# A graph layer on eight cores: transposed coefficients of the first group computed directly, and two output tiles seeded with x

**Profile.** One profiled execution on the slowest core, in us unless ns is written; L12 is line 12 of the kernel. 1 busy time (PEld: TensorE's weight loads), 2 busy tenths in 40 slices (PEclk: granted clock), 3 DMA queues, 4 the chain that ended last, 5 costly groups with the idle time before them and its releaser, 6 DMA issues.

```text
span 105.6 us, 1730 instructions; the slowest of 8 cores (103.1 to 105.6 us)
## 1 busy us (share of the span) xinstructions
PE 97.8 (93%) x478; PEld 82.9 (79%) x478; DVE 68.0 (64%) x140; ACT 46.4 (44%) x91; POOL 17.9 (17%) x55
## 2 busy tenths in 40 slices
PE   5999999999999999999999499999999999999910
PEld 5986888888889888888888298888888888889900
DVE  1334997799770977862425873793239899886880
ACT  2604352987543842222209042832227064856280
POOL 5000002000001000074000000018000133754440
PEclk9999999999999999999999999999999999999995
DMA  1879999999918200000600000000300002052225
GB/s 28 200 164 283 305 326 328 294 237 275 328 36 321 79 0 6 0 0 2 94 5 0 0 0 0 6 0 2 89 11 3 0 0 99 7 201 99 99 99 199
DMA packets 7160, 11.15 MB, mean 106 GB/s; under 512 B 1392, under 2 KB 2160, under 8 KB 7152
## 3 DMA queue, kind: packets, MB, share of 16 engines
q1 hardware_dynamic: 6720, 10.66, 34.6%
q10 hardware_dynamic: 432, 0.39, 1.1%
HBM read 8.95 MB, written 2.11 MB: 105 GB/s over the span
## 4 chain that ended last, share of the span: by engine, by line
PE 62%; DMA 12%; DVE 10%; issue 5%; ACT 3%; POOL 2%; SPq 1%; POOLq 1%; DVEq 0%; ACTq 0%
PE ring L472 18%; PE ring L373 8%; PE ring L390 8%; DMA stage<-wT_grav 6%; PE gram L521 6%; PE gram L390 5%; PE ring L409 5%; DMA spread<-cols_dram 5%; PE ring L501 3%; PE aux L390 3%; PE cross_T L390 3%; PE ring L438 3%; DVE sym L816 2%; DMA cols_dram<-cols 1%; DVE stage L887 1%
## 5 line engine op out<-in xcount | busy, mean ns | idle before, releaser
L777 DVE TENSOR_TENSOR w_lo<-ring,w_hi 128x512 fp32r<-128x512 f32 (+1 forms) x12 | 8.0, 667 | 8.7 <-ACT w_hi L606 8.5
L472 PE MATMUL ring<-w_hi,hT_hi 128*128 128x512 f32 (+1 forms) x36 | 13.2, 368 | 0.0
L472 PE MATMUL ring<-w_lo,hT_hi 128*128 128x512 f32 (+1 forms) x36 | 13.2, 367 | 0.0
L472 PE MATMUL ring<-w_hi,hT_lo 128*128 128x512 f32 (+1 forms) x36 | 13.2, 366 | 0.0
L390 PE MATMUL ring<-hT_hi,w_hi 128*128 128x512 f32 x32 | 12.6, 392 | 0.0
L781 DVE TENSOR_TENSOR w_lo<-stage,w_hi 128x512 fp32r<-128x512 f32 x16 | 10.6, 686 | 3.0 <-ACT w_hi L598 3.0
L390 PE MATMUL ring<-hT_lo,w_hi 128*128 128x512 f32 x32 | 12.5, 390 | 0.0
L390 PE MATMUL ring<-hT_hi,w_lo 128*128 128x512 f32 x32 | 12.5, 390 | 0.0
L606 ACT ACTIVATE zT<-ring 128x512 fp32r<-128x512 f32 x12 | 7.1, 598 | 11.0 <-PE ring L390 8.8
L606 ACT ACTIVATE w_hi<-ring 128x512 fp32r<-128x512 f32 (+1 forms) x12 | 6.9, 578 | 10.8 <-PE ring L472 6.2
L777 DVE TENSOR_TENSOR zT<-ring,zT 128x512 fp32r<-128x512 f32 x12 | 8.2, 690 | 4.6 <-ACT zT L606 4.5
(11 more groups left out here) (139 smaller groups left out, 190.9 us busy)
## 6 DMA issues: line engine op xcount, KB each, us to landing
stage<-x SPq DMA_DIRECT2D x2, 1024.0 KB, 10.7
stage<-xT SPq DMA_DIRECT2D x7, 256.0 KB, 8.5
out<-stage SPq DMA_DIRECT2D x7, 256.0 KB, 2.1
stage<-wT_grav SPq DMA_DIRECT2D x4, 256.0 KB, 8.1
stage<-w_v SPq DMA_DIRECT2D x4, 256.0 KB, 5.9
stage<-wT_o SPq DMA_DIRECT2D x4, 256.0 KB, 8.0
stage<-wT_lang SPq DMA_DIRECT2D x3, 256.0 KB, 7.9
spread<-cols_dram SPq DMA_DIRECT2D x4, 128.0 KB, 3.2
```

Of the source, the lines that this page charges most:

```text
L472: last = pe.matmul(bank(name), a[g][:, c, tile], b[:, c, cols_], start=(c == 0 and n == 0), stop=(c == DC - 1 and n == 2))
L777: dve.tensor_tensor(dst, bank(name), hi_part.bitcast(F32), ALU.subtract).then_inc(ring_drained, 1)
```

**Old kernel.**

| what | value |
|---|---|
| median of 3 runs | 107.17 us |
| time of the profiled execution | 107.42 us |
| its span, slowest core (core 4) | 105.6 us |
| TensorE busy on core 4 | 97.8 us, 93% |
| VectorE, ScalarE, GpSimd busy on core 4 | 68.0, 46.4, 17.9 us |
| matmul of 128x512 columns, one | 366 to 392 ns |

**Reference program.**

```python
z_l = einsum('bnd,ed->bne', h, W_lang)
z_g = einsum('bnd,ed->bne', h, W_grav)
v = einsum('bnd,ed->bne', h, W_V)
zn = z_l / maximum(norm(z_l, axis=-1, keepdims=True), EPS)
A_l = maximum(einsum('bnd,bmd->bnm', zn, zn), 0.0) * not_eye
sq = sum(z_g * z_g, axis=-1, keepdims=True)
d2 = maximum(sq + swapaxes(sq, -1, -2) - 2.0 * einsum('bnd,bmd->bnm', z_g, z_g), 0.0)
A_g = exp(-d2 / (2.0 * sigma * sigma)) * not_eye
K_l = row_stochastic(A_l, adj)      # A * adj, then each row divided by its sum
K_g = row_stochastic(A_g, adj)
K = w_l * K_l + (1.0 - w_l) * K_g   # w_l = sigmoid(gate_logit)
out = einsum('bnd,ed->bne', einsum('bnm,bmd->bnd', K, v), W_O)
result = layernorm(x + out)
```

**Modification.**

- Group 0's transposed K is no longer made by TensorE. GpSimd builds the transposed attention (the Gram products are symmetric) with a transposed mask from a new input `adj_T`, VectorE's row factors go to DRAM and come back spread along the rows (`spread_factors`), and VectorE multiplies and adds right behind `c_part(3)`. The transposes, `combine` and `k_part` of group 0 are gone; group 1 keeps them.
- `z_part(1, GRAV, 2)` moves ahead of the exponentials on ScalarE and ahead of `gravity(0)` on VectorE; the row sums and factors become a function of their own (`factors`) behind `z_part(1, GRAV, 3)`.
- ScalarE copies the x rows of `out` (1, 2) and of the first half of (1, 3) into the two Gram banks once these have been read. Their `out` products accumulate onto them; `residual(1, 2)` on VectorE and the two x-row products of that half on TensorE are gone, and statistics and normalisation of (1, 2) read PSUM.
- The last 256 columns of `v` are copied, and multiplied, in two pieces of 128.

```diff
+    LAST_PIECES = (slice(0, P), slice(P, HALF))
...
+    SEEDED = {("out", 1, TILES - 2): 1, ("out", 1, TILES - 1, 0): 2}
...
+                 ("out", 1, TILES - 2): gram_banks[:, 0, :], ("out", 1, TILES - 1, 0): gram_banks[:, 1, :]}
+        ring_jobs = [name for name in order if name not in SPARE]
+        SLOT = {name: i for i, name in enumerate(ring_jobs)}
...
-        def slot_of(job):
-
-            return job if job < RING else job - len(SPARE)
-
-        def job_in(slot):
-            return slot if slot < RING else slot + len(SPARE)
+        def freed_by(name):
+
+            return JOB[ring_jobs[SLOT[name] - RING]] + 1
 
         def bank(name):
 
-            b = SPARE[name] if name in SPARE else ring[slot_of(JOB[name]) % RING]
+            b = SPARE[name] if name in SPARE else ring[SLOT[name] % RING]
...
+            def spread_factors():
+
+                sp.wait_ge(factor_ready, 2)
+                sp.dma_start(factor_dram, factor[:, :, :].rearrange("p t w -> p (t w)")).then_inc(factor_stored, 16)
+                sp.wait_ge(factor_stored, 16)
+                for a in range(2):
+                    rows_a = slice(a * N, (a + 1) * N)
+                    sp.dma_start(factor_spread[rows_a, :, :, :].rearrange("p n t w -> p (n t w)"),
+                                 factor_dram[rows_a, :].rearrange("n c -> (n c)").partition_broadcast(N)
+                                 ).then_inc(factor_loaded, 16)
+
             spread_cols(0)
+            spread_factors()
...
+            def transposed_lang():
+
+                pool.wait_ge(sym_ready, 4)
+                pool.wait_ge(mask_ready, 2)
+                pool.tensor_scalar(lang_T[:, :, :], sym[:, :, LANG, :], 0.0, None, ALU.max).then_inc(lang_T_ready, 1)
+                pool.wait_ge(lang_T_ready, 1)
+                pool.tensor_tensor(att_T[:, :, LANG, :], lang_T[:, :, :], over_tiles(mask_T),
+                                   ALU.mult).then_inc(lang_T_ready, 1)
+                pool.wait_ge(lang_T_ready, 2)
+                pool.wait_ge(cols_ready, 3)
+                pool.tensor_tensor(att_T[:, :, LANG, :], att_T[:, :, LANG, :],
+                                   cols[:, :, LANG:LANG + 1].to_broadcast([P, TILES, N]),
+                                   ALU.mult).then_inc(lang_T_ready, 1)
+
+            def transposed_grav():
+
+                pool.wait_ge(exp_ready, TILES)
+                pool.wait_ge(grav_ready, 1)
+                pool.tensor_scalar(grav_T[:, :, :], expd[:, :, :], 1.0, None, ALU.min).then_inc(grav_T_ready, 1)
+                pool.wait_ge(grav_T_ready, 1)
+                pool.tensor_tensor(att_T[:, :, GRAV, :], grav_T[:, :, :], over_tiles(mask_T),
+                                   ALU.mult).then_inc(grav_T_ready, 1)
...
             def residual(name):
 
                 take(name)
-                cols_ = columns_of(name)
                 pe.wait_ge(last_rows_hi_ready, 1)
                 pe.wait_ge(last_rows_lo_ready, 1)
                 for n, part in enumerate((last_rows_hi, last_rows_lo)):
-                    pe.matmul(bank(name), ident_r[:, :], part[:, cols_], start=(n == 0), stop=False,
+                    pe.matmul(bank(name), ident_r[:, :], part, start=(n == 0), stop=False,
                               skip_group_check=True)
...
             def last_out_job():
 
                 name = ("out", *LAST, 1)
                 pe.wait_ge(last_kT_ready, 1)
-                pe.wait_ge(hi_written, HI_COUNT["v", *LAST, 1])
-                pe.matmul(bank(name), last_kT[:, :], last_v[:, :], start=False, stop=True,
-                          skip_group_check=True).then_inc(ring_filled, 1)
+                for i, piece in enumerate(LAST_PIECES):
+                    pe.wait_ge(hi_written, HI_COUNT["v", *LAST, 1] + i)
+                    last = pe.matmul(bank(name)[:, piece], last_kT[:, :], last_v[:, piece], start=False, stop=True,
+                                     skip_group_check=True)
+                last.then_inc(ring_filled, 1)
 
...
             grams(1, GRAV)
             c_job(1)
             cross_transposes(1)
-            k_transposes(0)
             c_job(2)
...
-            residual(("out", 1, 3, 0))
             residual(("out", 1, 3, 1))
             out_job(("out", 1, 3, 0))
             last_out_job()
...
+            def last_v_pieces():
+                name = ("v", *LAST, 1)
+                act.wait_ge(ring_filled, JOB[name] + 1)
+                for piece in LAST_PIECES:
+                    act.activation(last_v[:, piece], bank(name)[:, piece], ACT.Copy).then_inc(hi_written, 1)
...
+                if g > 0:
+                    act.wait_ge(grav_T_ready, 2)
+                    act.wait_ge(grav_ready, g)
...
+            def direct_kT_part():
+
+                act.wait_ge(kT_ready, 1)
+                for a in range(2):
+                    act.activation(own(kT_hi, a, slice(0, TILES)), kT_own[a * N:(a + 1) * N, :, :],
+                                   ACT.Copy).then_inc(kT_hi_ready, 1)
...
+            def seed(name):
+
+                _, g, t = name[:3]
+                act.wait_ge(rows_loaded[g], 16)
+                act.wait_ge(gram_read, GROUPS * 4)
+                act.activation(bank(name), rows[g][:, t, columns_of(name)], ACT.Copy).then_inc(seeded, 1)
...
-                act.activation(rows[g][:, t, :], rows[g][:, t, :], ACT.Identity, bias=shift[:, i:i + 1],
+                summed = bank(("out", g, t)) if ("out", g, t) in SEEDED else rows[g][:, t, :]
+                act.activation(rows[g][:, t, :], summed, ACT.Identity, bias=shift[:, i:i + 1],
                                scale=rstd[:, i:i + 1]).then_inc(out_ready[g], 1)
...
+            z_part(1, GRAV, 2)
             exps(0)
-            z_part(1, GRAV, 2)
             z_part(1, GRAV, 3)
-            k_part(0)
             c_part(0)
             cross_copies(1, GRAV)
             c_part(1)
-            kT_part(0)
+            seed(("out", 1, 2))
+            seed(("out", 1, 3, 0))
             last_rows_part()
...
             c_part(3)
+            direct_kT_part()
             v_part(("v", 0, 0))
             v_part(("v", 0, 1))
             exps(1)
             v_part(("v", 0, 2))
...
-            hi(("v", 1, 3, 1), last_v[:, :])
+            last_v_pieces()
...
+            def direct_kT():
+
+                dve.wait_ge(factor_loaded, 32)
+                dve.wait_ge(lang_T_ready, 3)
+                dve.wait_ge(grav_T_ready, 2)
+                dve.tensor_tensor(flat(att_T[:, :, :, :]), flat(att_T[:, :, :, :]),
+                                  factor_spread[:, :, :, :].rearrange("p n t w -> p (t w) n"),
+                                  ALU.mult).then_inc(scaled_T_ready, 1)
+                dve.wait_ge(scaled_T_ready, 1)
+                dve.tensor_tensor(kT_own[:, :, :], att_T[:, :, LANG, :], att_T[:, :, GRAV, :],
+                                  ALU.add).then_inc(kT_ready, 1)
+
+            def direct_kT_part():
+
+                for a in range(2):
+                    dve.wait_ge(kT_hi_ready, a + 1)
+                    dve.tensor_tensor(own(kT_lo, a, slice(0, TILES)), kT_own[a * N:(a + 1) * N, :, :],
+                                      own(kT_hi, a, slice(0, TILES)).bitcast(F32),
+                                      ALU.subtract).then_inc(kT_lo_ready, 1)
+
...
-                dve.wait_ge(ring_drained, JOB["out", g, t] + 1)
-                dve.bn_stats(stats[:, g * TILES + t, 0, :], rows[g][:, t, :]).then_inc(stats_ready, 1)
+                name = ("out", g, t)
+                dve.wait_ge(ring_filled if name in SEEDED else ring_drained, JOB[name] + 1)
+                summed = bank(name) if name in SEEDED else rows[g][:, t, :]
...
+            z_part(1, GRAV, 2)
             gravity(0)
-            z_part(1, GRAV, 2)
             z_part(1, GRAV, 3)
-            combine(0)
-            k_part(0)
+            factors(0)
...
             c_part(3)
+            direct_kT()
+            direct_kT_part()
...
             distances(1)
             residual(0, 0)
             statistics(0, 0)
             gravity(1)
+            factors(1)
             aggregate(0, 0)
             v_part(("v", 0, 2))
-            combine(1)
+            combine()
             residual(0, 1)
-            k_part(1)
+            k_part()
             v_part(("v", 0, 3))
             statistics(0, 1)
...
-            residual(1, 2)
             statistics(1, 2)
```

More of the change, by code:

```diff
@@ L17, with adj_resnorm @@
 LANG, GRAV, VAL, OUT = range(4)
-def adj_resnorm(nc, x, xT, wT_lang, wT_grav, w_v, wT_o, adj, gate_logit, log_sigma, out):
+def adj_resnorm(nc, x, xT, wT_lang, wT_grav, w_v, wT_o, adj, adj_T, gate_logit, log_sigma, out):
     GRAPHS, N, D = x.shape
@@ L59, in adj_resnorm @@
         SPARE = {("z", 0, GRAV, 0): aux[:, :], ("z", 0, GRAV, 1): cross_T[:, :, :].rearrange("p t n -> p (t n)"),
-                 ("z", 0, GRAV, 2): gram_banks[:, 0, :], ("z", 0, GRAV, 3): gram_banks[:, 1, :]}
```

(97 more changed lines are left out.)

1 line of the change is left out of this document (removed).

**Predicted.** TensorE was taken to bound the kernel wherever the change acts. For the slowest core, 0.3 (break) + 0.45 (transposes) + 0.3 (end) = 1.05 us, so 107.17 becomes about 106.1 us, range 104.8 to 107.2.

**Effect.** The changed kernel took 106.55 us (median of 22 runs, 104.89 to 117.79), the kernel before beside it 107.34 us (22 runs). The ratios in this document are of undisturbed executions alone, which leaves few of some kernels (9 of the 22 runs of the changed one), so the mean over all runs is given beside them. Over all runs but those above 112 us it is 106.97 us before (48 runs, all that were taken of the kernel before in the experiments) and 106.12 us after (21 runs), a gain of 0.85 us; against the 21 such runs of the kernel before that were taken beside the changed one (107.11 us) it is 1.00 us.

A forecast was written before the change was run, and what follows sets the result against it.

The forecast's parts named there:

- The break: TensorE's 1.51 us wait on core 4 before group 1's Gram products closes; slowest core gains only 0.3 us.
- The transposes: Group 0's transposes leave TensorE's queue, which saves every core 0.45 us.
- just in time: VectorE's and ScalarE's steps for group 0's transposed K end near 75 us, soon enough for the first `out`.
- The new spread of the factors: Factors ready near 60 us; their store and a spread of 5.13 us land near 67.
- The end: A VectorE addition of 0.66 us goes, but the last statistics also need late products; only about 0.3 us counted.
- the strongest way to a slower kernel: VectorE's strided multiplication makes the first `out` wait 1 to 2 us for K's remainder; about 107.5 us, no separate chance.

**Why the prediction was right, and where its steps missed.**

It said that the kernel would gain about 1 us and stay within 2%, at 106.1 us in a range of 104.8 to 107.2. The measured 106.55 us lies in the range. The median fell by 0.79 us and the mean by 0.85, and the ratio of 0.9874 would be 1.35 us on the forecast's base of 107.17. The direction and the size held. Not all of that is merit: two terms of the sum were too large, one was too small and one source was missing, and these errors came near to cancelling, which is luck.

**The main cause.** The largest part of the gain is the new order of VectorE's and ScalarE's queues around group 0's gravity: alone it took 0.50 of the 0.85 us off the mean time. TensorE's Gram products of group 1 wait for two remainders on VectorE. Before, these stood behind the distances, the exponentials, the row sums and the factors, all of which wait for a DMA that spreads a column over the rows. When that spread landed late, TensorE stopped: 1.51 us on one core of the profile. With only the new order in the kernel before, the time ratio was 0.9948 (0.9908 to 0.9988), while the time from a core's first Gram product to the end of VectorE's last instruction (its fixed length from here on) stayed at 70.14 or 70.15 us.

That the late spread stopped TensorE, and that the new order removes the stop, is shown. With the spread delayed on purpose by one small transfer, the old order broke on all eight cores and lost 1.66 us up to VectorE's last instruction (median of the cores); the new order broke on two and lost 0.07 us. In the whole time the old order lost 2.34 us by that delay and the changed kernel still 0.91, nearly all of it behind VectorE's last instruction. And with everything of the change but the order, a core whose distances began 23.28 us after its first Gram product had TensorE idle for 1.27 us, where in the changed kernel one that began them at 23.44 had no break.

How much of the gain the order makes is less firm. All of the change without it took 0.34 us off the mean, and its ratio, 0.9889 (0.9819 to 0.9959), is from three runs; the difference between 0.50 and 0.34 lies within the noise.

**The break, predicted at 0.3 us, was mis-sized: the new order alone gave 0.50.** The reasoning was that the break would go on one core, and two others at 105.0 and 105.3 us would take over as the slowest. In that one execution they would have. But those two were long for another reason: their first Gram product came at 32.2 and 32.5 us, where the others had it at 30.2 to 31.1. The metric is drawn anew in each execution: a late spread may hit any core, and add to a late start. Nor was core 4 the only one hit: core 5 waited 0.38 us for its spread, and its fixed length was 0.28 us longer. In kernels with the old order and no added delay 114 of 672 cores (the kernel before, with the direct K alone, with the seeds alone, and with both) took 104.5 us or more, with the new order 21 of 264. What is left with the new order is at least in part late starts: the one such core in a profile without the added delay had its first Gram product at 32.59 us and no break.

**The transposes, predicted at 0.45 us, gave 0.29.** Group 0's transposes left TensorE's queue in full, but the step that the directly computed K would be there "just in time" failed: about 0.17 us came back at the first `out`. VectorE's strided multiplication took 1.13 us, and the remainder of the transposed K was ready only as TensorE reached for it. Core 1 after the change, timelines of VectorE and of TensorE's weight loads:

```profile
71.05 1.13 DVE L950 TENSOR_TENSOR att_T<-att_T,factor_spread 128x512 f32<-128x512 f32 x1
72.28 0.42 DVE L954 TENSOR_TENSOR kT_own<-att_T 128x256 f32<-128x256 f32 x1
73.32 0.42 DVE L961 TENSOR_TENSOR kT_lo<-kT_own,kT_hi 64x256 fp32r<-64x256 f32 x1 [0.61 <-ACT kT_hi L698]
74.14 0.42 DVE L961 TENSOR_TENSOR kT_lo<-kT_own,kT_hi 64x256 fp32r<-64x256 f32 x1 [0.40 <-issue]
```
```profile
74.47 0.19 PEld L525 LDWEIGHTS ring<-w_hi,hT_lo 128*128 128x128 f32 x1
74.97 0.19 PEld L554 LDWEIGHTS ring<-w_hi,kT_hi 128*128 128x128 f32 x1 [0.32 <-issue]
```

The remainder ends at 74.56, and the weight load that waits for it begins at 74.97, 0.41 us later; without a wait it would have begun near 74.69, with the product before it. The third product of that `out` waits for the remainder of `v`, which stands behind K's on VectorE and ended at 75.28; its load began 0.11 us later, and that product came 0.24 us behind the second, as usual, so that wait cost next to nothing. The forecast had put the end of these steps near 75 and called that enough, without the 0.41 us. The new spread of the factors was harmless: on this core it was issued by 61.9 us and took at most 3.1 us to land, long ahead of its use at 71.05. On core 5 it took up to 5.5 us, which is near 67 and still ahead. The 0.29 hold with the new order only. With the old order and the direct K, GpSimd's mask product meets VectorE's last operation on the factors (0.38 us in place of 0.17), the remainders come later, and about 0.1 us of it is lost: the direct K alone shortened the fixed length by 0.12 to 0.21 us.

**The end, predicted at 0.3 us, gave 0.10.** The x rows copied ahead into two banks (the seeds) took a VectorE addition off the end, and the last `v` copy was cut in two pieces. From the start of the last full `v` job in the chain to VectorE's end a core took 10.56 us before and 10.46 after, and with the seeds and pieces alone also 10.46. The dropped addition of 0.66 us only turned VectorE's work into waiting. The timeline of VectorE, core 5 after the change:

```profile
97.24 0.15 DVE L1018 TENSOR_SCALAR var_eps<-moments 128x1 f32<-128x1 f32 x1 [0.18 <-DVE moments L1011]
97.86 0.43 DVE L1003 BATCH_NORM_STATS2 stats<-gram 128x6 f32<-128x256 f32 x1 [0.46 <-PE gram L554]
98.47 0.43 DVE L1003 BATCH_NORM_STATS2 stats<-ring 128x6 f32<-128x256 f32 x1 [0.18 <-PE ring L564]
99.07 0.21 DVE L1011 BATCH_NORM_AGGREGATE moments<-stats 128x2 f32<-128x12 f32 x1 [0.17 <-ACT stats L729]
```

Before, the statistics of both halves ran back to back, one group of 0.85 us. Now each of them waits for TensorE's last products (0.46 and 0.18 us), as the forecast had feared; it had still left three times what there was.

**A part outside the spans was not forecast.** The time less the slowest span fell from 1.86 to 1.58 us in the mean. It was 1.97 us with the order alone, 1.80 with the seeds alone, 1.68 with the direct K alone and 1.59 with direct K and seeds together. So 0.28 of the 0.85 us lies where no trace looks. It came with the direct K, but it need not be the direct K that makes it: the kernel before with one small transfer added had 1.64 us, against 1.91 in the runs beside it. What this time is made of, and why it changes, is not known.

Put together: the mean time fell by 0.85 us; 0.58 of it is the slowest core's span (105.11 and 104.53 us) and 0.28 lies outside. Of the 0.58, the fixed length gives 0.38 less 0.08 for the store, and the rest, 0.28, is what is left for avoided breaks and chance. The new order alone took 0.62 us off the slowest span and added 0.11 outside it, so the parts and the whole agree only roughly; each ratio has an interval of some 0.5% to either side.

The forecast named as the strongest way to a slower kernel a first `out` that waits 1 to 2 us for K. That was the right place, at about a tenth of the size.

**What to carry to other kernels.**

Where one in-order queue serves both the work that keeps the bottleneck engine going and work that waits for a DMA, put the former ahead of everything that the DMA holds up, even where the profile of an undisturbed core shows no wait: the metric of eight cores is set by whichever core draws the late transfer. Of a value that is ready just as it is needed, ask also how long the consumer takes to go on behind it (0.41 us for the first `out` here, 0.11 for its third product). An addition taken from an engine near the end is worth only the distance to the next thing that its successor waits for: here 0.10 of 0.66 us.

**What the runs showed of the hardware.**

- The landing of each half of group 0's spread (128 KB) took 2.8 to 3.2 us on six cores of the kernel before and up to 5.1 us on core 4, with no other transfer of that core under way. VectorE's reduction with one input just ahead of it overlapped the same product and was not slowed (0.68 us). The Trainium skill, "SBUF — State Buffer", section "Terms", says that VectorE and GpSimd share one pair of ports by an exclusive lock held for the whole instruction; the trace agrees for the operation with two inputs.
- Idle time of TensorE can cost more than its length. With the spread delayed in the kernel before, core 5's TensorE was idle for 2.06 us, then ran at a granted clock of 0.50 (1.2 GHz) from 62 to 65 us, and the core took 1.5 us longer from its first Gram product to VectorE's end than one that had been idle for 2.09 us and kept its clock. Of the eight cores with a break in that profile it was the only one.
- Some cores start late: cores 3 and 7 of the kernel before had their first Gram product at 32.2 and 32.5 us, the others at 30.2 to 31.1, and so did one or two cores in each of three experiments (32.5 to 32.8). The cores of the changed kernel's profile had it at 29.8 to 31.0. It is the largest difference left between cores, and nothing in the change is aimed at it.
